# The end steps of a two-layer MoE kernel load the turned rows from DRAM; the bias row joins the residual in the expert loop

## What was changed

- The rows that the first routing has turned (`xt`) are also stored to DRAM (`turned_rows`), from the SyncE queue, and a slot of the ring is written again only when its store has landed. The end steps load them into two buffers `xT4` and no longer turn the normalized rows; `end_xT` is gone on TensorE and ScalarE.
- The bias row is added to the residual on VectorE in the expert loop, a second add over 128 x 1024, instead of a matmul of 33 rows for each bank in the end steps.
- Wv and Wo are multiplied once, ahead of the expert loop (`wM`), so that the attention vector needs `end_att` alone; `end_val` is gone.
- On VectorE the expert sums and the hidden product of step n+1 are moved into step n, around the wait for the reciprocal deviations, and the attention add comes before the second half of them.
- The first weights of the second layer share one semaphore.

```diff
--- before.py
+++ after.py
@@ -69,6 +69,7 @@
+    xts = nc.dram_tensor("turned_rows", [NT // 2, P, 2, DK, P], f32).ap()
@@ -202,7 +203,7 @@
-        wvT = sb("wvT", [P, DK, D], f32, cE1)
+        wM = sb("wM", [P, DK, D], f32, cE1)
@@ -225,14 +226,12 @@
-        xT4, gT4 = pair[:, 0, :, :], pair[:, 1, :, :]
+        gT4 = pair[:, 1, :, :]
...
-        bo_r = sb("bo_r", [33, D], f32r, cE)
-        bo_h = sb("bo_h", [33, D], f32r, cE)
-        one_r = sb("one_r", [33, P], f32r, cE)
+        sb("egap", [P, 2 * D + P], f32, cE)
@@ -260,6 +259,8 @@
+        sb("xgap", [P, 416], f32, cE)
+        xT4 = (sb("xT4", [P, 4, DK, P], f32, cE), pair[:, 0, :, :].rearrange("p k m -> p (k m)").rearrange("p (a k m) -> p a k m", a=4, k=DK))
@@ -398,12 +399,22 @@
+                def turned_out(b):
...
+                    for n in range(b * NH2, (b + 1) * NH2):
+                        sp.wait_ge(sem(f"xt_ready{n % 2}"), n // 2 + 1)
+                        sp.dma_start(xts[n], xt[:, n % 4, :, :, :]).then_inc(sem(f"turned{n % 4}"), 16)
...
-                sp.dma_start(dcg[:, :], Dm_in.rearrange("(g l) -> l g", l=CG)).then_inc(sem("dcg_in"), 16)
+                    if b >= 4:
+                        turned_out(b - 4)
+                sp.dma_start(dcg[:, :], Dm_in.rearrange("(g l) -> l g", l=CG)).then_inc(sem("cols_in"), 16)
...
+                for b in range(NB - 4, NB):
+                    turned_out(b)
@@ -439,6 +450,13 @@
+                def turned_in(n):
+                    sp.dma_start(xT4[n % 2][:, :, :, :].rearrange("p (h a) k m -> p h (a k m)", h=2),
+                                 xts[2 * n:2 * n + 2].rearrange("h p a k m -> p h (a k m)")).then_inc(sem(f"turned{n % 2}"), 16)
...
+                for j in range(4):
+                    sp.wait_ge(sem(f"turned{j}"), 16 * (NT // 8))
+                turned_in(0)
@@ -453,6 +471,9 @@
+                sp.wait_ge(sem("eT_ps"), Q0)
+                sp.wait_ge(sem("e_idx"), Q0 // 4)
+                turned_in(1)
@@ -466,6 +487,8 @@
+                        sp.wait_ge(sem("gu4_ps"), n - 1)
+                        turned_in(n)
@@ -473,9 +496,9 @@
-                        sp.dma_start(w1_raw[:, :, :], w1_v[0]).then_inc(sem("w1_first"), 16)
-                        sp.dma_start(w2_raw[:, :, :], w2_v[0]).then_inc(sem("w2_first"), 16)
-                        sp.dma_start(b1c[:, :, :], b1_in.rearrange("e (k p) -> p e k", p=P)).then_inc(sem("b1_in"), 16)
+                        sp.dma_start(w1_raw[:, :, :], w1_v[0]).then_inc(sem("first_in"), 16)
+                        sp.dma_start(w2_raw[:, :, :], w2_v[0]).then_inc(sem("first_in"), 16)
+                        sp.dma_start(b1c[:, :, :], b1_in.rearrange("e (k p) -> p e k", p=P)).then_inc(sem("first_in"), 16)
@@ -534,6 +557,8 @@
+            for j in range(4):
+                pool.wait_ge(sem(f"turned{j}"), 16 * (NT // 8))
@@ -723,6 +748,7 @@
+                    act.wait_ge(sem(f"turned{n % 4}"), 16 * (n // 4))
...
             def store_logits(b):
@@ -857,13 +883,6 @@
-            def end_xT(n):
-                act.wait_ge(sem("xT_ps"), n + 1)
-                if n:
-                    act.wait_ge(sem("gu4_ps"), n)
-                for k in range(DK):
-                    nc.scalar.activation(xT4[:, k, :], bank[k][:, :], ACT.Copy).then_inc(sem("xT4"), 1)
...
             def end_gelu(n):
@@ -898,10 +917,10 @@
             def end_vrep(b):
-                act.wait_ge(sem("val_ps"), b + 1)
+                act.wait_ge(sem("xtot"), b + 1)
...
-                nc.scalar.activation(vrep[:, :, :], bank[2][:, 0:DK].unsqueeze(2).broadcast_to([P, DK, P]), ACT.Copy).then_inc(sem("vrep"), 1)
+                nc.scalar.activation(vrep[:, :, :], xtot[:, :].unsqueeze(2).broadcast_to([P, DK, P]), ACT.Copy).then_inc(sem("vrep"), 1)
...
             def end_attr(b):
@@ -909,16 +928,13 @@
-            act.wait_ge(sem("cols_in"), 32)
+            act.wait_ge(sem("cols_in"), 48)
...
-            end_xT(0)
...
             for n in range(2 * NB):
...
-                if more:
-                    end_xT(n + 1)
@@ -944,11 +960,11 @@
-                act.wait_ge(sem(f"w{k}_first"), 16)
+                act.wait_ge(sem("first_in"), 48)
...
-            act.wait_ge(sem("b1_in"), 16)
+            act.wait_ge(sem("first_in"), 48)
...
             def high(n):
@@ -1148,14 +1164,20 @@
-            for j in range(3):
+            for j in (2, 0):
...
-            pe.wait_ge(sem("wT"), 3)
...
+            pe.wait_ge(sem("wT"), 1)
+            for kd in range(DK):
+                for m in range(DK):
+                    last = nc.tensor.matmul(bank[7][:, kd * D:(kd + 1) * D], raws[1][:, m, kd * P:(kd + 1) * P], waT[:, m, :],
+                                            start=(m == 0 and kd == 0), stop=(m == DK - 1), skip_group_check=True)
+            last.then_inc(sem("wT_ps"), 1)
+            pe.wait_ge(sem("wT"), 2)
@@ -1224,6 +1246,7 @@
+                        pe.wait_ge(sem("wT"), 3)
@@ -1247,24 +1270,17 @@
-            def end_xT(n):
+            def end_zT(n):
+                pe.wait_ge(sem("z_rows"), n + 1)
...
-                        last = nc.tensor.transpose(bank[k][:, a * P:(a + 1) * P], xn[:, n * 4 + a, k * P:(k + 1) * P], ident[:, :])
-                last.then_inc(sem("xT_ps"), 1)
...
-            def end_zT(n):
-                pe.wait_ge(sem("z_rows"), n + 1)
-                pe.wait_ge(sem("xT4"), n * 2 + 2)
-                for k in range(DK):
-                    for a in range(4):
...
             def end_gu(n):
-                pe.wait_ge(sem("xT4"), n * 2 + 2)
+                pe.wait_ge(sem(f"turned{n % 2}"), 16 * (NT // 8 + n // 2 + 1))
@@ -1272,7 +1288,7 @@
-                        last = nc.tensor.matmul(bank[2 + j][:, :], sgu[:, k, j * I:(j + 1) * I], xT4[:, k, :], start=(k == 0), stop=(k == DK - 1))
+                        last = nc.tensor.matmul(bank[2 + j][:, :].rearrange("p (a m) -> p a m", a=4), sgu[:, k, j * I:(j + 1) * I], xT4[n % 2][:, :, k, :], start=(k == 0), stop=(k == DK - 1))
...
             def out_bank(a):
@@ -1283,11 +1299,8 @@
-                    if a % 2 == 0:
-                        nc.tensor.matmul(bank[4 + a // 2][:, :].rearrange("p (c d) -> p c d", c=2), one_r[:, :],
-                                         bo_r[:, :].unsqueeze(1).broadcast_to([33, 2, D]), start=True, stop=False, skip_group_check=True)
...
-                        nc.tensor.matmul(out_bank(a), gT4[:, k, a * P:(a + 1) * P], woT[:, k, :], start=False, stop=False, skip_group_check=True)
+                        nc.tensor.matmul(out_bank(a), gT4[:, k, a * P:(a + 1) * P], woT[:, k, :], start=(k == 0 and a % 2 == 0), stop=False, skip_group_check=True)
...
             def end_shared(n):
@@ -1332,41 +1345,27 @@
-            def end_val(b):
-                pe.wait_ge(sem("xtot"), b + 1)
-                for m in range(DK):
-                    for k in range(DK):
-                        last = nc.tensor.matmul(bank[2][:, m:m + 1], wvT[:, k, m * P:(m + 1) * P], xtot[:, k:k + 1], start=(k == 0), stop=(k == DK - 1))
-                last.then_inc(sem("val_ps"), 1)
...
             def end_att(b):
...
-                    last = nc.tensor.matmul(bank[3][:, 0:D], vrep[:, k, :], waT[:, k, :], start=(k == 0), stop=(k == DK - 1))
+                    last = nc.tensor.matmul(bank[3][:, 0:D], vrep[:, k, :], wM[:, k, :], start=(k == 0), stop=(k == DK - 1))
...
-            end_xT(0)
...
             for n in range(2 * NB):
...
-                if n == 0:
-                    pe.wait_ge(sem("bo_r"), 1)
...
-                if n % 2 and b >= 0:
-                    pe.wait_ge(sem("hT4"), n + 1)
-                    end_val(b)
-                if more:
-                    end_xT(n + 1)
...
+                    pe.wait_ge(sem("hT4"), n + 1)
@@ -1384,7 +1383,6 @@
-            end_val(NB - 1)
@@ -1677,6 +1675,7 @@
+                    dve.wait_ge(sem(f"turned{n % 4}"), 16 * (n // 4))
@@ -1705,7 +1704,7 @@
-            dve.wait_ge(sem("dcg_in"), 16)
+            dve.wait_ge(sem("cols_in"), 48)
@@ -1738,8 +1737,8 @@
-            for j, w in enumerate((woT, wvT, waT)):
-                dve.wait_ge(sem("wT_ps"), j + 1)
+            for n, (w, j) in enumerate(((waT, 2), (woT, 0), (wM, 7))):
+                dve.wait_ge(sem("wT_ps"), n + 1)
@@ -1784,9 +1783,11 @@
-                    dve.sem_inc(sem("xr_sum"), 1)
...
+                if a == 2:
+                    z.run(v.tensor_tensor(xr[:, :, :], xr[:, :, :], bo[:, :].unsqueeze(1).broadcast_to([P, 4, D]), ALU.add))
+                    dve.sem_inc(sem("xr_sum"), 1)
@@ -1802,8 +1803,9 @@
+            dve.wait_ge(sem("shared_in"), 64)
...
-                z.enter(t, 19, 1)
+                z.enter(t, 20, 1)
@@ -1840,15 +1842,15 @@
-            def end_experts(n):
+            def end_experts(n, k):
...
-                dve.wait_ge(sem(f"xg_in{r}"), n // 2 * 16 + 16)
-                dve.wait_ge(sem(f"yl_in{r}"), n // 2 * 16 + 16)
-                for k in range(2):
-                    for a in range(4):
```

(39 more changed lines are left out.)

## The computation

```python
xn = _layernorm(x)
# _L0_attn_ref: state-space scan over the 1024 rows, then
#   y = gelu(_layernorm(y, ln_w, ln_b)) @ W_out.T + b_out;  return x + y
# _L0_ffn_ref: router, top 2 of 8 experts, silu(x@wg)*(x@wu)@wd, and a shared expert
#   shared = _silu(x @ sw_gate) * (x @ sw_up) @ sw_down
x = x + _L0_attn_ref(xn, ...) + _L0_ffn_ref(xn, ...)
xn = _layernorm(x)
# _L1_attn_ref: the softmax runs over an axis of one head, so it is 1 and
#   the result is, for each batch, (sum over rows of xn) @ Wv.T @ wo.T, the same for all its rows
# _L1_ffn_ref: top 2 of 8 experts with a capacity of 2048 rows each, relu(x@w1+b1)@w2+b2
x = x + _L1_attn_ref(xn, ...) + _L1_ffn_ref(xn, ...)
```

## The kernel as it stood

| | |
|---|---|
| Time, median of 3 | 1608.61 us (1602.75 to 1609.41) |
| Profiled execution: time, span | 1610.87 us, 1609.2 us |
| Mean granted TensorE clock | 0.956 of full speed |
| TensorE busy | 1500.5 us, 93% |
| VectorE busy | 1011.8 us, 63% |
| GpSimd busy | 835.6 us, 52% |
| ScalarE busy | 647.9 us, 40% |
| Moved by DMA | 221.06 MB, mean 137 GB/s |

### Its profile

One profiled execution on the slowest core, in us unless ns is written; L12 is line 12 of the kernel. 1 busy time (PEld: TensorE's weight loads), 2 busy tenths in 40 slices (PEclk: granted clock), 3 DMA queues, 4 the chain that ended last, 5 costly groups with the idle time before them and its releaser, 6 DMA issues. The chain is left out here.

```text
span 1609.2 us, 35258 instructions
## 1 busy us (share of the span) xinstructions
PE 1500.5 (93%) x11617; PEld 1282.2 (80%) x11619; DVE 1011.8 (63%) x2538; ACT 647.9 (40%) x1489; POOL 835.6 (52%) x782
## 2 busy tenths in 40 slices
PE   6788999999999999999639999999999999999996
PEld 6687878788888666766429989889988989988995
DVE  5674022367777567777845866668585775866663
ACT  4855012366666676565422232222222232232231
POOL 2127776266666316657653645454563554546432
PEclk8999579999999999999769999999999999999998
DMA  5314579767776536759333233222322323223210
GB/s 166 107 34 154 165 210 278 209 232 235 236 235 228 182 127 192 233 185 264 132 122 96 79 109 99 65 76 80 112 79 64 99 69 112 83 98 104 66 47 33
DMA packets 164481, 221.06 MB, mean 137 GB/s; under 512 B 30052, under 2 KB 126380, under 8 KB 164352
## 3 DMA queue, kind: packets, MB, share of 16 engines
q1 hardware_dynamic: 124560, 118.62, 25.5%
q0 software_dynamic: 35680, 100.41, 17.7%
q10 hardware_dynamic: 4112, 0.26, 0.2%
HBM read 133.14 MB, written 87.84 MB: 137 GB/s over the span
## 5 line engine op out<-in xcount | busy, mean ns | idle before, releaser
L971 ACT ACTIVATE hf<-bank,b1c 128x512 f32<-128x512 f32 x256 | 176.7, 690 | 540.8 <-PE bank L1409 453.8
L1422 PE MATMUL bank<-w2h,hTh 128*128 128x256 f32 x1024 | 292.3, 285 | 0.0
L1422 PE MATMUL bank<-w2h,hTl 128*128 128x256 f32 x1024 | 289.7, 283 | 0.0
L1422 PE MATMUL bank<-w2l,hTh 128*128 128x256 f32 x1024 | 289.7, 283 | 0.0
L657 POOL DMA_INDIRECT out_dram<-fp,idxu x128 | 131.3, 1026 | 219.5 <-DVEq L2022 182.4
L2006 DVE TENSOR_TENSOR hTl<-hf,hTh 128x512 fp32r<-128x512 f32 x256 | 237.7, 929 | 8.8
L649 POOL DMA_INDIRECT fp<-out_dram,idxu x128 | 136.7, 1068 | 172.8 <-issue 94.0
L1409 PE MATMUL bank<-fTh,w1h 128*128 128x512 f32 x512 | 206.3, 403 | 7.1 <-issue 4.5
L1409 PE MATMUL bank<-fTl,w1h 128*128 128x512 f32 x512 | 203.2, 397 | 0.0
L1409 PE MATMUL bank<-fTh,w1l 128*128 128x512 f32 x512 | 202.5, 396 | 0.0
L1422 PEld LDWEIGHTS bank<-w2l,hTh 128*128 128x128 f32 x1024 | 196.5, 192 | 0.0
(11 more groups left out here) (309 smaller groups left out, 2730.4 us busy)
## 6 DMA issues: line engine op xcount, KB each, us to landing
er<-dispatched SPq DMA_DIRECT2D x34, 518.0 KB, 4.1
fr<-dispatched SPq DMA_DIRECT2D x32, 518.0 KB, 3.8
th<-conv_kernels SPq DMA_DIRECT2D x32, 512.0 KB, 6.2
yl<-expert_rows SPq DMA_DIRECT2D x16, 1024.0 KB, 7.8
wr<-in_L_ffn_w_dram POOLq DMA_DIRECT2D x14, 1024.0 KB, 6.1
xr<-in_L_attn_x_dram SPq DMA_DIRECT2D x16, 512.0 KB
x_and_norm<-xr SPq DMA_DIRECT2D x16, 512.0 KB, 2.7
xg<-x_and_norm SPq DMA_DIRECT2D x16, 512.0 KB, 4.4
```

What stands on the lines that cost most here:

```text
L971: nc.scalar.activation(hf[:, j % 2, :], bank[2 + j % 2][:, :], ACT.Relu, bias=b1c[:, ds(e, 1), j]).then_inc(sem("hf"), 1)
L1422: last = nc.tensor.matmul(o, x, y[r][:, j, :], start=(j == 0 and i == 0 and a % 2 == 0), stop=(j == HK - 1 and i == 2), skip_group_check=True)
```

## On the chip

Slower: a run takes 3.8% more time than it did.

The changed kernel takes 1670.69 us (median of 8 runs, 1665.86 to 1673.26) against 1609.15 us (8 runs, 1602.75 to 1612.4) for the kernel before: a ratio of 1.0384 with a 95% interval of 1.0365 to 1.0404. It is slower by 61.5 us. The profiled execution took 1665.15 us, so the two traces show 54 of these 62 us.

What follows compares the result with a forecast made beforehand. TensorE was taken to bound the end steps. Gains of 25, 13 and 1 us (first step's bias-row wait), less 2 (storing turned rows), 2 (second add) and 3 us (leftover dispatches), made 32 us less: 1577 us, range 1562 to 1595.

Steps and rivals of the forecast that it cites:

- The term: Expert loop: the second add, of the bias row onto the residual on VectorE, was to cost 2 us in all.
- TensorE sets the pace of the end steps: Sixteen end steps: TensorE, busy for 28.9 of 30 us against VectorE's 22.1, was taken to set the 15.4 us step.
- 3.2 us of work a step: End steps: turning, bias matmuls, value matmuls and a wait leave TensorE's path; 51 us over sixteen steps if nothing took over.
- 38 us in all: End steps: 2.3 us less in each of eleven steps with dispatches (25 us), 2.6 us less in the first five (13 us).
- the prediction's next limit: End steps with dispatches: about 13.1 us a step was expected once TensorE's work is taken away.
- GpSimd named as a limit of throughput: End steps: eight dispatches of 1.31 us and a power op of about 1.2 us need some 11.7 us a step.
- The 3 us that the prediction set down for dispatches left over at the end: After the end steps: leftover dispatches were to cost 3 us, since GpSimd is nearly full.
- The rival for a slower kernel: Late expert rows, 0.5 us an end step, and store waits, 8 us in the first stage: 1625 us; slower given 0.02.

## Looking back

### Why the prediction was wrong

The prediction had 1577 us, 32 us faster. The change made the kernel 61.5 us slower, 1670.69 us against 1609.15.

- **The main cause: the bias row's second add in the expert loop, and the signal that came with it.** The prediction gave this add 2 us in all. It cost 66.5 us: with it left out, and the signal given after the first add again, the kernel took 1604.17 us instead of 1670.69, and a trip of eight expert tiles 13.56 us instead of 17.65. The term was mis-sized thirtyfold. It was given without a working, and it counts nothing for what stands behind the add in two programs; that VectorE had idle time there (busy for 71%, and the add takes 1.2 us a trip) did not help.
- **First half of it, SyncE's order.** The store of the residual (x plus the normalized rows) waits for VectorE's signal, and the load of the next four expert tiles stands behind that wait in the same program. The signal moved two tiles later and the load of tiles went out 3.5 us after it could have. With the signal late and no add, the kernel took 1630.63 us, 26.5 us above the one without either. The Trainium skill's page "DMA: Bandwidth & Descriptors", in its section "Anatomy of one DMA — SWDGE (gpsimd) path", says that any semaphore wait happens on the issuing sequencer before dispatch and that the DMA engines only consume their queues. The section is about DMAs that GpSimd issues; the trace shows the same for SyncE, with the load at 433.96 us, 1.0 us behind a store at 432.96 us that has nothing to do with it.
- **Second half, VectorE's order.** The add stands in the one tile of four in which VectorE also computes the row numbers, ahead of the gated product that TensorE waits for (1.0 us in the trip that was read). With the load of tiles put ahead of the wait and the add kept, the kernel took 1629.98 us, 25.8 us above the one without either. The two parts sum to 3.25 of 4.09 us a trip; the rest comes from having both, as the wait for tiles grows from 12.5 to 25.6 us when the add delays the signal further.
- **"TensorE sets the pace of the end steps", so that what is taken from it is gained.** The prediction took 3.2 us of work a step from TensorE and expected 2.3 to 2.6 of them as time, 38 us in all. From VectorE's first sum of an end step to its last the time fell by 7.6 us. TensorE was busy for 220.4 of 231.1 us there, so it did come near to a limit, but the next one lay right above it: a ring through four engines. It goes from the slots on VectorE over ten dispatches and a power op on GpSimd to the deviations on VectorE, the logits on ScalarE and TensorE, the choice on VectorE, the ranks on TensorE, and slots again. It took 30.8 us for two steps before and 30.4 after, where the prediction's next limit was 26.2 (13.1 us a step). So TensorE's busy time fell by 31.9 us and its waiting rose by 24.2. With six dispatches issued behind the power op instead of eight, and nothing else changed, two steps took 27.9 us in the changed kernel and 29.6 in the kernel before; in the latter TensorE was then busy for 29.3 of 29.6 us. The Trainium skill's page "Perfetto Trace Analysis", section "Identifying the Most-Contended Engine", warns that matmul busy time is a poor measure of how close TensorE is to its limit, and takes the share of useful arithmetic and the weight loads' busy time instead. The trace shows how far the two lie apart here: the weight loads were busy for 154.7 of 231.1 us, or 67%, against 95% for the matmuls. Whether TensorE could have done the same work in less time, no run here shows.
- **GpSimd named as a limit of throughput.** The prediction had its 11.7 us of work a step as a floor that a step of 13.1 us stays above. The work was about right, at 1.31 us a dispatch before and 65.0 us over 48, or 1.35 us, after; but it is the order of this work that counts, since the power op of every second step stands behind ten dispatches.
- **The gain of the other parts** came before the dispatches begin: from the first sum to the fourth, 41.2 us before and 37.0 after. The twelve steps with dispatches gave 3.4 us more. With the second add left out the whole of the change gives 0.45%, and this is all that is left of the forecast. The 3 us that the prediction set down for dispatches left over at the end did not show either: 22 were left behind the last power op before and after, and the last sum to the first block load took 38.7 us both times.
- **The rival for a slower kernel** was late loads of turned rows and a wait for their stores in the first stage. Neither showed as a cost. The expert rows made VectorE wait once, for 5.1 us, and a store of turned rows made ScalarE wait once, for 1.2 us. The first expert result came at 309.1 us against 311.9, but other traces with either form of this stage have it at 313.2 to 314.9, so nothing follows from this difference.
- **What the runs did not settle.** With six dispatches in place of eight the fifteen intervals of the changed kernel got 9.5 us shorter, and the tail behind them 10.0 us longer. From the first dispatch to the last it took 222.3 us after the change and 222.7 with six dispatches there; 225.8 in the kernel before, and 231.2 with six there. The 128 dispatches at 1.31 us are 168 us of this; of the rest, 29.9 us are waits for slots in the changed kernel. The first load of a second-layer block starts 2.6 to 2.7 us behind the start of the last dispatch in all four, so it is this whole stretch, and not the one between the sums, that a gain has to shorten; no run tried an order that does.

### What to carry to other kernels

An operation that is added to an engine with idle time is priced by what stands behind it, in that engine's program and in the program of every queue that waits for its signal; look at what a DMA queue issues next before a signal is moved. An engine that is busy for 95% of a stage is worth relieving only down to the next limit: where several engines hand work around a ring, add up the ring from one timeline, and test it by moving one piece of it, before work is taken from the busiest engine. And a shorter stage helps only if what it leaves over does not lengthen the next.

### What was not expected of the hardware

- The costs of a late load of expert tiles and of a late gated product did not simply add. Apart they cost 1.78 and 1.47 us a trip, together 4.09, as the operation that makes the product late also makes the load later.
- The loop had hardly any slack in front of the tile loads: a load took 4.1 us to land before the change (median), and TensorE turned its first tile 5.1 us after it was issued (432.85 to 437.93 us). So it could be about 1 us later without a stall. After the change it came 3.5 us later than its buffer was free, and took 4.7 us to land.
- 8 MB written and 8 MB read again (237.81 MB moved against 221.06) show up only in one wait of 1.2 us for a store of turned rows and perhaps in one of 5.1 us for expert rows. No run left them out alone, and with the second add gone the kernel that has them is 0.45% faster than the one before.
